# Softmax maximum taken off by GpSimd's two-operand form on every second head, transposes five heads behind, two casts fewer per batch

## What was changed

- GpSimd takes the maximum off with `tensor_tensor`, the maximum broadcast as a second operand: one 128x512 instruction per head in layers 0 and 3, two (128x128 and 128x256) in layer 1. It took two `tensor_scalar`.
- ScalarE does the odd heads in all three layers: 8 of 16, where it did 7 in layers 0 and 3, and 8 in layer 1.
- Transposes (and the exponentials) come 5 steps behind the scores, not 3, and the steps that follow from it move with them.
- The third bfloat16 part is written by the second subtraction itself, so two casts of a batch's split go (6 casts and 4 subtractions before, 4 and 4 after). The split on GpSimd stands in the even steps.
- The copy of the products out of PSUM goes from ScalarE to VectorE.

```diff
--- before.py
+++ after.py
@@ -44,8 +44,7 @@
 RS = 8
 PS = 4
 TS = 8
-T_LAG = 3
-FIN_AT = T_LAG + 6
+T_LAG = 5
 T_LAG2 = 2
@@ -367,7 +366,7 @@
-        DIFF_ACT = {0: (1, 3, 6, 8, 10, 13, 15), 1: (0, 2, 4, 6, 8, 10, 12, 14), 3: (1, 3, 6, 8, 10, 13, 15)}
+        DIFF_ACT = {0: range(1, NH, 2), 1: range(1, NH, 2), 3: range(1, NH, 2)}
         def reached(eng, signal, b, per, n):
@@ -394,27 +393,26 @@
         def split_dve(dve, layer, b):
-            sb = nth[layer] * 10 * BATCH + 10 * b
+            sb = nth[layer] * 8 * BATCH + 8 * b
             S3, R = split_bufs(layer)
             src = (HT, CT) if layer == 0 else (QTa, KTa)
             if b:
                 dve.wait_ge(parts_out, b * 32 + nth[layer] * 32 * BATCH)
             n = 0
             for w in (1, 0):
-                for i in range(PARTS):
+                for i in range(PARTS - 1):
                     left = src[w][:, :, bs(b)] if i == 0 else R[:, w]
                     if i:
                         dve.wait_ge(split_done, sb + n)
                     dve.tensor_copy(S3[:, w, i], left).then_inc(split_done, 1)
-                    n += 1
-                    if i < PARTS - 1:
-                        dve.wait_ge(split_done, sb + n)
-                        dve.tensor_tensor(R[:, w], left, S3[:, w, i], ALU.subtract).then_inc(split_done, 1)
-                        n += 1
+                    dve.wait_ge(split_done, sb + n + 1)
+                    dve.tensor_tensor(R[:, w] if i == 0 else S3[:, w, 2], left, S3[:, w, i], ALU.subtract
+                                      ).then_inc(split_done, 1)
+                    n += 2
         def split_pool(pool, layer, b, n):
-            sb = nth[layer] * 10 * BATCH
+            sb = nth[layer] * 8 * BATCH
             S3, R = split_bufs(layer)
             src = (HT, CT) if layer == 0 else (QTa, KTa)
             i, w = n // 4, n % 2
@@ -423,18 +421,19 @@
                 pool.wait_ge(parts_out, b * 32 + nth[layer] * 32 * BATCH)
                 pool.sem_inc(waited_pool, 1)
             elif n >= 2:
-                pool.wait_ge(split_done, b * 10 + (sb + n - 1))
+                pool.wait_ge(split_done, b * 8 + (sb + n - 1))
                 pool.sem_inc(waited_pool, 1)
             if n % 4 < 2:
                 pool.tensor_copy(S3[:, w, i], left).then_inc(split_done, 1)
             else:
-                pool.tensor_tensor(R[:, w], left, S3[:, w, i], ALU.subtract).then_inc(split_done, 1)
+                pool.tensor_tensor(R[:, w] if i == 0 else S3[:, w, 2], left, S3[:, w, i], ALU.subtract
+                                   ).then_inc(split_done, 1)
         def att_load_sp(sp, layer, b, r, pair, first):
             s = att[layer]
             S3, R = split_bufs(layer)
-            sb = nth[layer] * 10 * BATCH
+            sb = nth[layer] * 8 * BATCH
             kb, wb = nth[layer] * 192 * BATCH // 2, nth[layer] * 32 * BATCH
             def write(w):
@@ -449,7 +448,7 @@
                                  ).then_inc(qk_rows[r], 16)
             if first:
                 for n, w in enumerate((1, 0)):
-                    sp.wait_ge(split_done, sb + 10 * b + 5 * (n + 1))
+                    sp.wait_ge(split_done, sb + 8 * b + 4 * (n + 1))
                     if n == 0 and kb:
                         sp.wait_ge(qk_rows[r], kb)
                     write(w)
@@ -459,7 +458,7 @@
                 sp.wait_ge(parts_out, wb + 32 * b + 32)
                 read(0)
                 return
-            sp.wait_ge(split_done, b * 10 + (sb + 10))
+            sp.wait_ge(split_done, b * 8 + (sb + 8))
             sp.sem_inc(waited_sp, 1)
             sp.wait_ge(qk_rows[r], pair * 192 + kb)
             for w in range(2):
@@ -526,10 +525,14 @@
             s = att[layer]
             b, k = b + k // NH, k % NH
             pool.wait_ge(s.sm, b * NH + k + 1)
-            pool.sem_inc(waited_pool, 1)
-            for qt in range(TPB):
-                x = Srow[:, k % RS, qt, 0:keys_of(layer, qt)]
-                ins = pool.tensor_scalar(x, x, nmax[:, k % RS, qt:qt + 1], None, ALU.subtract)
+            if layer == 1:
+                for qt in range(TPB):
+                    n = keys_of(layer, qt)
+                    x = Srow[:, k % RS, qt, 0:n]
+                    ins = pool.tensor_tensor(x, x, nmax[:, k % RS, qt:qt + 1].broadcast_to([P, n]), ALU.subtract)
+            else:
+                x = Srow[:, k % RS, :, :]
+                ins = pool.tensor_tensor(x, x, nmax[:, k % RS, :].unsqueeze(2).broadcast_to([P, TPB, SEQ]), ALU.subtract)
             ins.then_inc(s.dp, 1)
         def diff_act(act, layer, b, k):
@@ -618,12 +621,12 @@
                                    start=(kt == 0), stop=(kt == TPB - 1), skip_group_check=True)
             mm.then_inc(s.av, 1)
-        def ocopy_act(act, layer, b, half):
+        def ocopy_dve(dve, layer, b, half):
             s = att[layer]
-            act.wait_ge(s.av, b * QUAD + 2 * (half + 1))
-            reached(act, s.ot, b, 1, 0)
-            act.activation(OTs[:, 2 * half:2 * half + 2, :], psum[:, 4 + half, :].rearrange("p (g t) -> p g t", g=2),
-                           ACT.Copy).then_inc(s.oc, 1)
+            dve.wait_ge(s.av, b * QUAD + 2 * (half + 1))
+            reached(dve, s.ot, b, 1, 0)
+            dve.tensor_copy(OTs[:, 2 * half:2 * half + 2, :], psum[:, 4 + half, :].rearrange("p (g t) -> p g t", g=2)
+                            ).then_inc(s.oc, 1)
         def otrans_pe(pe, layer, b):
@@ -703,7 +706,10 @@
         own_bias = sem("bias0")
-        OCOPY_AT, OTRANS_AT, YNORM_AT, YTRANS_AT, WO_AT = (12, 4), 5, 6, 8, 10
+        PV_AT01 = T_LAG + QUAD
+        OCOPY_AT = (PV_AT01 + QUAD, PV_AT01 + 3 * QUAD - NH)
+        OTRANS_AT = OCOPY_AT[1] + 1
+        YNORM_AT, YTRANS_AT, WO_AT = OTRANS_AT + 1, OTRANS_AT + 3, OTRANS_AT + 5
         def att_step_pe(pe, layer, b, pair, r, k, cur, prev):
             if cur:
@@ -713,8 +719,8 @@
                 scores_pe(pe, layer, b, k, r)
             if cur if k >= T_LAG else prev:
                 trans_pe(pe, layer, b, k - T_LAG)
-            if k % QUAD == 3 and (cur if k >= T_LAG + QUAD else prev):
-                g = (k - T_LAG - QUAD) // QUAD
+            if (k - PV_AT01) % QUAD == 0 and (cur if k >= PV_AT01 else prev):
+                g = (k - PV_AT01) // QUAD
                 if g >= 0:
                     pv_pe(pe, layer, b, r, g)
                 else:
@@ -731,10 +737,6 @@
                 expt_act(act, layer, b, k - T_LAG)
             if (k - 1) % NH in DIFF_ACT[layer] and (cur if k else prev):
                 diff_act(act, layer, b, k - 1)
-            if prev and k == OCOPY_AT[1]:
-                ocopy_act(act, layer, b - 1, 1)
-            if cur and k == OCOPY_AT[0]:
-                ocopy_act(act, layer, b, 0)
             if prev and layer and k == YTRANS_AT:
                 ycopy_act(act, layer, b - 1)
@@ -747,6 +749,10 @@
                     ins.then_inc(own_bias, 1)
                     dve.wait_ge(own_bias, b + 1)
                 max_dve(dve, layer, b, k)
+            if prev and k == OCOPY_AT[1]:
+                ocopy_dve(dve, layer, b - 1, 1)
+            if cur and k == OCOPY_AT[0]:
+                ocopy_dve(dve, layer, b, 0)
             if prev and k == YNORM_AT:
                 ynorm_dve(dve, layer, b - 1)
             if prev and k == (WO_AT + 1 if layer else YNORM_AT + 1):
@@ -755,10 +761,10 @@
         def att_step_pool(pool, layer, b, r, k, cur, prev, later, nxt):
             if (k - 1) % NH not in DIFF_ACT[layer] and (cur if k else prev):
                 diff_pool(pool, layer, b, k - 1)
-            if later and 1 <= k <= 10:
-                split_pool(pool, layer, b + 2, k - 1)
-            if nxt and k in (12, 14):
-                values_pool(pool, layer, b + 1, 1 - r, (k - 12) // 2)
+            if later and k % 2 == 0:
+                split_pool(pool, layer, b + 2, k // 2)
+            if nxt and k in (11, 13):
+                values_pool(pool, layer, b + 1, 1 - r, (k - 11) // 2)
         def att_loop(eng, layer, step, last=WO_AT + 2, eng_stats=False):
             for r in range(2):
```

## The computation

```python
# layers 0, 1, 3: q, k, v are (B, 16 heads, 256, 16)
scores = einsum('bhsd,bhtd->bhst', q, k) * scale     # layer 3: q, k of unit length, times a scale per head
probs  = softmax(scores + bias)                      # layer 0: mask of -999999; layer 1: strictly causal; layer 3: a bias
out    = einsum('bhst,bhtd->bhsd', probs, v)         # then the heads side by side; layers 1 and 3: @ Wo + bo
x = x + tanh(g) * out
```

## Where the time went without the edit

| | us |
|---|---|
| median of 3 runs (lowest to highest) | 2915.55 (2910.16 to 2915.61) |
| the profiled execution: its own time / its span | 2915.46 / 2913.7 |
| busy: PE / VectorE / ScalarE / GpSimd | 2380.5 / 1071.6 / 973.4 / 828.5 |
| one batch by the chain of waits, layer 0: batches with a split beside them / the last two | 26.2 / 22.4 |
| the same, layer 1 | 21.6 / 19.1 |
| the same, layer 3 | 26.0 / 24.1 |

### One profiled run, no edit

One profiled execution on the slowest core, in us unless ns is written; L12 is line 12 of the kernel. 1 busy time (PEld: TensorE's weight loads), 2 busy tenths in 40 slices (PEclk: granted clock), 3 DMA queues, 4 the chain that ended last, 5 costly groups with the idle time before them and its releaser, 6 DMA issues.

```text
span 2913.7 us, 40415 instructions
## 1 busy us (share of the span) xinstructions
PE 2380.5 (82%) x12748; PEld 1734.6 (60%) x12748; DVE 1071.6 (37%) x3385; ACT 973.4 (33%) x2237; POOL 828.5 (28%) x1051
## 2 busy tenths in 40 slices
PE   3777577799999994989898699999996577619993
PEld 2444355555777773666665566688873255518882
DVE  5556555511111124455545521111016555511222
ACT  2655266311111112545554321222223266402220
POOL 2996099240000004000000040000014398341114
PEclk6998799799999996999999799999998699859996
DMA  6544276020444434000000210045531555025553
GB/s 136 99 84 113 45 115 102 31 96 34 156 172 164 151 117 126 1 1 1 0 0 1 76 65 31 0 168 197 199 130 49 87 88 86 0 105 186 190 200 119
DMA packets 134380, 271.29 MB, mean 93 GB/s; under 512 B 14096, under 2 KB 118588, under 8 KB 125696
## 3 DMA queue, kind: packets, MB, share of 16 engines
q1 hardware_dynamic: 115840, 117.65, 18.8%
q0 software_dynamic: 18432, 152.33, 14.1%
HBM read 214.04 MB, written 56.36 MB: 93 GB/s over the span
## 4 chain that ended last, share of the span: by engine, by line
PE 63%; POOL 11%; issue 9%; DVE 6%; DMA 5%; ACT 4%; SPq 1%; POOLq 0%; DVEq 0%; ACTq 0%
PE psum L1679 17%; PE psum L1690 11%; PE psum L1494 7%; POOL Srow L532 6%; PE psum L1508 5%; PE psum L995 2%; PE psum L1040 2%; PE psum L1107 2%; DMA arena<-yrows,Srow 2%; PE psum L1055 2%; POOL arena L1652 2%; PE psum L841 2%; PE psum L988 1%; PE psum L587 1%; PE psum L555 1%
## 5 line engine op out<-in xcount | busy, mean ns | idle before, releaser
L1679 PE MATMUL psum<-arena 128*128 128x256 f32 (+1 forms) x2400 | 537.3, 383 | 6.2 <-DMA arena<-in_f3r,Srow 4.2
L1679 PEld LDWEIGHTS psum<-arena 128*128 128x128 f32 (+1 forms) x2400 | 439.2, 187 | 95.5 <-issue 23.4
L532 POOL TENSOR_SCALAR Srow<-Srow,nmax 128x256 f32<-128x256 f32 (+1 forms) x416 | 364.0, 886 | 90.4 <-DVE nmax L519 90.2
L519 DVE CUSTOM_DVE_ANT_0 Srow<-psum,biasL 128x256 f32<-128x256 f32 (+1 forms) x768 | 269.6, 399 | 265.1 <-PE psum L502 261.7
L1690 PE MATMUL psum<-arena 128*128 128x256 f32 x1504 | 348.3, 384 | 0.0
L555 PE MATMUL psum<-ident,Srow 128*128 128x128 f32 x1408 | 236.6, 289 | 103.5 <-POOL Srow L532 94.1
L1690 PEld LDWEIGHTS psum<-arena 128*128 128x128 f32 x1504 | 275.9, 190 | 54.0 <-issue 22.2
L568 ACT ACTIVATE PTb<-psum 128x512 f32<-128x512 f32 (+1 forms) x384 | 215.3, 561 | 209.9 <-PE psum L555 206.6
L1635 POOL COPY Srow<-Srow 128x1 uint32 (+1 forms) x64 | 11.7, 183 | 958.1 <-ACT arena L1704 502.4
L1745 DVE TENSOR_TENSOR arena<-arena,psum 128x256 f32<-128x256 f32 x224 | 94.2, 420 | 503.0 <-ACT arena L1723 503.0
L555 PEld LDWEIGHTS psum<-ident,Srow 128*128 128x128 f32 x1408 | 165.8, 146 | 149.9 <-POOL Srow L532 126.2
(11 more groups left out here) (257 smaller groups left out, 3100.6 us busy)
## 6 DMA issues: line engine op xcount, KB each, us to landing
arena<-parts SPq DMA_DIRECT2D x288, 128.0 KB, 5.9
arena<-xrows SPq DMA_DIRECT2D x64, 256.0 KB, 2.8
yrows<-arena SPq DMA_DIRECT2D x64, 256.0 KB, 2.1
parts<-HT SPq DMA_DIRECT2D x32, 384.0 KB, 3.1
parts<-arena SPq DMA_DIRECT2D x16, 384.0 KB, 3.1
xrows<-arena SPq DMA_DIRECT2D x1, 5888.0 KB, 23.3
arena<-in_f2s SPq DMA_DIRECT2D x2, 2180.0 KB, 11.0
arena<-in_w SPq DMA_DIRECT2D x6, 512.0 KB, 3.9
```

Of the source, the lines that this page charges most:

```text
L519: ins = dve.tensor_tensor_reduce(Srow[:, k % RS, qt, 0:n], psum[:, k % 2, qt * SEQ:qt * SEQ + n], biasL[:, qt, 0:n], -1.0, 3.0e38, ALU.add ...
L532: ins = pool.tensor_scalar(x, x, nmax[:, k % RS, qt:qt + 1], None, ALU.subtract)
L1679: mm = pe.matmul(psum[0:w, bank + n % 2, 0:GT], wv[:, kc, k * P:k * P + w], XT[:, s, kc, :], start=(kc == 0), stop=(kc == DC - 1))
```

## On the chip

Run time went down by 3.1%.

| | before | after |
|---|---|---|
| median (lowest to highest), us | 2913.93 (2910.16 to 2915.61) | 2823.34 (2820.78 to 2828.76) |
| ratio, 95% interval | | 0.9693 (0.9674 to 0.9713) |
| span of the profiled execution, us | 2913.7 | 2824.0 |

The account below looks back on a forecast made before the run. GpSimd was taken to bound the three attentions; gains of 38, 24 and 31 us in layers 0, 1 and 3 made 93, of which 88 were taken off, giving 2828 us, with 2790 to 2862 for 8 in 10.

Parts of the forecast that it names:

- GpSimd is the limit: Attentions of three layers: GpSimd busy 51.0 of 53 us in layer 0, 132.8 of 135 in layer 1; no other engine passes 77%.
- The size of the new instruction: GpSimd's two-operand subtraction: 1158 ns on 128x512, as in the split; about 1.2 us a head in layer 1.
- The rival: GpSimd's broadcast operand is slow: 2.4 us a head, batch 27 us in layers 0 and 3, whole about 2925; slower 0.03.
- The next limit: Batches in the attentions: gain smaller than GpSimd's relief, as next limits stand close; layer 1 about 18 us, layer 3 about 21.5.
- The term for layer 1: Layer 1's attention: batch from 21.6 to about 18 us, 6 x 3.6 + 2 x 1 = 24 us gained.
- its sum of 93: Gains of the three attentions together: layer 0 38 us, layer 1 24, layer 3 31.
- for steps that jam: Allowance on the whole gain: 88 us taken off the time instead of the summed 93.
- The short lag holds a batch without a split: Layer 0 without split: GpSimd has slack, short lag holds the batch at 22.4 us; five heads of lag give 20.5.

## Afterwards

### Why the prediction was right, and where it missed

**Main cause.** GpSimd's subtraction of the maximum was what the attentions of layers 0, 1 and 3 waited for, and the two-operand form nearly halves it: 1071 ns for a head's 128x512, where two one-operand instructions of 128x256 took 938 each. The kernel before with this form alone, and nothing else of the change, took 2829.2 us (ratio 0.9702, 0.9669 to 0.9735): 84 of the 91 us that the whole change brings. TensorE's transposes waited 94.1 us for this subtraction before, and 8.0 us with the new form alone. The whole change without the form took 2891.1.

**"GpSimd is the limit": right.** Before, it was busy 25.2 of 27.0 us of a batch in layer 0, all 21.6 of 21.6 in layer 1, and 24.9 of 26.0 in layer 3, for which the forecast had read no row. Raising the lag from 3 to 5 alone gained 25 us in all and left such batches at 25.3, 21.4 and 24.8 us, where they had been 26.2, 21.6 and 26.0.

**The size of the new instruction: right, from a neighbour's row.** The forecast took the 1158 ns of the split's two-operand instruction on the same shape; the broadcast operand came to 1071, and to 1.02 us a head in layer 1, where 1.2 was forecast. GpSimd has 16 us of work a batch, where 17 to 18 were forecast. The rival, that the broadcast makes it slow (2.4 us a head), did not occur. The Trainium skill (GPSIMD Engine Reference, section 3.1, Elementwise, side-by-side cycle accounting) gives a two-input `tensor_tensor` about 2.6 cycles an element; at the 1.2 GHz of that page 512 elements are an estimated 1109 ns, and the trace, with 1071, is 3% below it. For the 256 and 128 elements of layer 1 the same estimate gives 555 and 277 ns, and the trace has 616 and 403, so the short ones cost more than it says.

**The next limit: near in layers 0 and 3, wrong in layer 1.** The forecast had a batch with a split fall to 20.5, 18 and 21.5 us in layers 0, 1 and 3; measured were 20.1, 19.2 and 20.8. So layer 0 gave 44.7 us (38 forecast), layer 3 37.4 (31), but layer 1 only 13.9 (24). The term for layer 1 is the step that failed, since the forecast never priced where the split was put. The split's eight instructions now stand in steps 0, 2, ... 14, so a split ends where the next begins, and the next may not write its buffer before the last has reached DRAM. GpSimd stands about 3 us a batch for that, with the subtractions behind it: in layer 1 its 16.06 us of work and 3.0 us of standing are the whole batch of 19.12. With the split in steps 1 to 8 and all else of the change kept, the wait is gone, the kernel took 2804.5 us (ratio 0.9621, 0.9603 to 0.9639), 19 less, and a batch of layer 1 took the 18.0 us of the forecast. Layer 1 then gave 22 us of its 24.

**The forecast's total: in part luck.** It came within 5 us (2828 against 2823.3) by errors that nearly cancel. Layers 0 and 3 gave 13 us more than forecast and layer 1 gave 10 less. Some of the 13 is in the first batch, which the forecast had at no gain beyond the others' 5.7 and 4.5 us: up to the first transposes of the products it is 7.6 us shorter in layer 0 and 9.2 in layer 3. The forecast took 5 us off its sum of 93 "for steps that jam", which no row gave. And 6 us went in code that the change does not touch (1744.4 us against 1738.2); the traces of the six other variants gave 1738.3 to 1745.4 us for the same stretch, and its cause stays open.

**"The short lag holds a batch without a split": half right.** Such a batch of layer 0 took 22.4 us, 20.5 were forecast, and it took 18.7 with the change. It fell to 19.7 with the lag alone, but also to 20.1 with the two-operand form alone, at a lag of 3: GpSimd's slow subtraction was a part of what held it. What the lag is worth hangs on the split's place. With the split in steps 1 to 8, a lag of 3 took 2835.1 us and a lag of 5 2804.5, 31 us. With the split in the even steps, a lag of 3 took 2883.1 and a lag of 5 2823.3, 60 us, since it must also cover GpSimd's stand: at a lag of 3 TensorE stood 3.35 to 3.74 us in each of five batches of layer 1, and in the one read us by us it then ran at half its clock for a time. At a lag of 5 it stood 3.46 us once and 1.2 to 1.5 us in the four batches after it, where the clock held.

**The rest of the change.** The two casts, ScalarE's heads and the copy on VectorE were not tried one by one. All three together, with a lag of 3 and the split in steps 1 to 8, took 2835.1 us, and the two-operand form without them 2829.2: their intervals (0.9688 to 0.9752, 0.9669 to 0.9735) overlap, so no gain of theirs shows once GpSimd has slack. By the timelines layer 1 is 4.6 us longer with them, layers 0 and 3 are 1.5 and 1.4 us shorter.

### What to carry to other kernels

When an engine is full in a stage, price its commonest instruction in another form, from a row of the same trace that has this form and shape: 1158 ns stood in the trace before, and 1071 were measured. Work that is moved in an in-order queue brings its waits with it: ask what each moved instruction waits for at its new place, and what stands behind it. A longer lag between engines can hide such a wait, and it then pays to look for the wait itself: 19 us more were had here by moving the split away from its wait.

### What the runs showed of the hardware

- On GpSimd, a `tensor_scalar` with a per-partition operand is slower than `tensor_tensor` with the same operand broadcast: 938 ns for 128x256 against 616, and 602 against 403 for 128x128.
- With the change at a lag of 3, TensorE stood 3.36 us in a batch of layer 1, and its granted clock fell from 1.00 to 0.50 before the stand was over, that is from 2.4 to 1.2 GHz. TensorE worked on from 427.09 us; the clock is 0.50 up to 431 us and 1.00 again from 432. The batch's mean was 0.86. In layer 3 of the same run the clock fell to 0.50 with a stand of 2.26 us. With the change at a lag of 5, stands of 1.2 to 1.5 us in four batches of layer 1 left it at 1.00. The Trainium skill (TensorE: Matmul & The Clock Gate, Part 1) gives 1.2 GHz as the clock of the idle state and 2.4 GHz as that of the busy one, and these readings agree.
